# Expert blocks of layer 1 taken in pairs, with one set of table loads and one transposed copy for two blocks

### Which function is being tuned?

```python
gate = gelu(einsum('besd,edf->besf', slots, Wg) + bg)
up = einsum('besd,edf->besf', slots, Wu) + bu
eout = einsum('besf,efo->beso', gate * up, Wd) + bd
...
out = einsum('bns,bso->bno', combine, eout)
...
q, k = l2norm(heads(Wq, bq)), l2norm(heads(Wk, bk))
attn = softmax(where(causal, -10000.0, clip(q @ k.T * SCALE)) / TEMP)
x = x + ((attn @ v) @ Wo.T + bo) * 0.5 * silu(out)
```

### Which lines change?

Two successive blocks 2m and 2m+1 form a pair. The first block's gate and up are copied from `pGU` to an f32 tile `gu_f` in SBUF (EV, VectorE), and the second block's gate and up go to `pGU` then. GC is one entry for both blocks: one load of the Gelu table, two activations, one load back; two products. T makes eight transposes into one PSUM bank, TC one copy of 128x512, and the two down products follow. The ring's units are in the order in which a pair uses them: gate and up of the first block, of the second, then down of both. `main_order` places an entry of a pair at assumed times from its start, pairs being 35 us apart.

```diff
+    def pair(m):
+        return [(0.0, ("GU", 2 * m)), (0.0, ("EV", m)), (11.5, ("GU", 2 * m + 1)),
+                (11.5, ("GC", m)), (21.0, ("T", m)), (21.0, ("TC", m)),
+                (24.0, ("D", 2 * m)), (30.0, ("D", 2 * m + 1))]
     for ent in base:
         out.append(ent)
         now += cost.get(ent[0], 0.0)
-        if wait:
-            ...
-        elif q < 4 * E1 and now >= BLK_US * q + 8.0:
-            out.append(("GU", q))
-            now += 3.9
-            wait = [[now, ("GC", q)], [now + 4.0, ("T", q)], [now, ("TC", q)],
-                    [now + 6.0, ("D", q)]]
-            q += 1
+        if not wait and m < 2 * E1 and now >= 2 * BLK_US * m + 8.0:
+            wait = [(now + dt, ent2) for dt, ent2 in pair(m)]
+            m += 1
+        if wait and now >= wait[0][0]:
+            ent2 = wait.pop(0)[1]
+            out.append(ent2)
+            now += took.get(ent2[0], 0.0)
+            if ent2[0] in ("GU", "T"):
+                out.append(wait.pop(0)[1])
...
+def ring_src(i):
+    m, w = i // 12, i % 12
+    if w < 8:
+        return 2 * m + w // 4, w % 4
+    return 2 * m + (w - 8) // 2, 4 + w % 2
...
 # TensorE
                     elif kind == "GU":
-                        if q >= 1:
-                            tn.wait_ge(s_ht, q)
+                        if q % 2 == 1:
+                            tn.wait_ge(s_gv, m + 1)
+                        elif m >= 1:
+                            tn.wait_ge(s_ht, m)
...
                     elif kind == "T":
-                        tn.wait_ge(s_hq, q + 1)
-                        for i in range(4):
+                        tn.wait_ge(s_hq, 2 * m + 2)
+                        for i in range(8):
...
 # ScalarE
                     elif kind == "GC":
                         tables.use(s, "gelu_and_others")
-                        s.wait_ge(s_wf, 6 * q + 3)
-                        if q >= 2:
-                            s.wait_ge(s_hq, q - 1)
+                        s.wait_ge(s_gv, m + 1)
+                        if m >= 1:
+                            s.wait_ge(s_hq, 2 * m)
                         tables.use(s, "gelu_and_others")
-                        s.activation(gate_sb[q % 2][64:128, :], pGU[0:64, :], ACT.Gelu
+                        s.activation(gate_sb[0][64:128, :], gu_f[0:64, :], ACT.Gelu
+                                     ).then_inc(s_gl, 1)
+                        s.wait_ge(s_wf, 12 * m + 7)
+                        s.activation(gate_sb[1][64:128, :], pGU[0:64, :], ACT.Gelu
                                      ).then_inc(s_gl, 1)
                         tables.use(s, "natural_log_exp_and_others")
...
 # VectorE
+                    elif kind == "EV":
+                        m = ent[1]
+                        v.wait_ge(s_wf, 12 * m + 4)
+                        if m >= 1:
+                            v.wait_ge(s_hq, 2 * m)
+                        v.tensor_copy(gu_f[:], pGU[:]).then_inc(s_gv, 1)
                     elif kind == "TC":
-                        v.wait_ge(s_tq, q + 1)
-                        if q >= 2:
-                            v.wait_ge(s_wf, 6 * (q - 2) + 6)
-                        v.tensor_copy(h1T[q % 2][:], pGU[:].bitcast(BF16)[:, 0:256]
+                        v.wait_ge(s_tq, m + 1)
+                        if m >= 1:
+                            v.wait_ge(s_wf, 12 * m)
+                        v.tensor_copy(h1T[:], pGU[:].bitcast(BF16)[:, 0:512]
                                       ).then_inc(s_ht, 1)
```

More of the change, by code:

```diff
@@ L108, in main_order @@
     cost = {"WO": 4.1, "TL": 3.7, "TT": 0.8, "VP": 4.1, "QP": 3.7, "SS": 0.6, "SC": 0.6, "AV": 0.6}
-    out, now, q, wait = [], 0.0, 0, []
+    out, now, m, wait = [], 0.0, 0, []
+    took = {"GU": 3.9, "D": 1.9, "T": 0.8}
+    def pair(m):
+        return [(0.0, ("GU", 2 * m)), (0.0, ("EV", m)), (11.5, ("GU", 2 * m + 1)),
+                (11.5, ("GC", m)), (21.0, ("T", m)), (21.0, ("TC", m)),
+                (24.0, ("D", 2 * m)), (30.0, ("D", 2 * m + 1))]
     for ent in base:
@@ L112, in main_order @@
         now += cost.get(ent[0], 0.0)
-        if wait:
[L114 to L117, removed]
-        elif q < 4 * E1 and now >= BLK_US * q + 8.0:
-            out.append(("GU", q))
-            now += 3.9
-            wait = [[now, ("GC", q)], [now + 4.0, ("T", q)], [now, ("TC", q)],
-                    [now + 6.0, ("D", q)]]
-            q += 1
+        if not wait and m < 2 * E1 and now >= 2 * BLK_US * m + 8.0:
[7 more added lines that the diff above has]
+                out.append(wait.pop(0)[1])
     out += [w[1] for w in wait]
-    for q in range(q, 4 * E1):
-        out += [(kind, q) for kind in ("GU", "GC", "T", "TC", "D")]
-    return out
+    for m in range(m, 2 * E1):
+        out += [w[1] for w in pair(m)]
+    return out
+def ring_src(i):
[3 more added lines that the diff above has]
+    return 2 * m + (w - 8) // 2, 4 + w % 2
 def build_core_program():
@@ L322, in pre_cast @@
             def pre_cast(g, k):
-                q, w = pre_unit(k) // 6, pre_unit(k) % 6
+                q, w = ring_src(pre_unit(k))
                 g.dma_start(out=w1p_d[k * 128:(k + 1) * 128, :],
@@ L1115, in build_core_program @@
         gate_sb = [zoneX[:, 14336 + i * 512:14848 + i * 512] for i in range(2)]
-        h1 = [zoneX[0:64, 15360 + i * 512:15872 + i * 512] for i in range(2)]
-        h1T = [sbuf(f"h1T{i}", [128, 256], BF16, l1) for i in range(2)]
+        h1 = [g[0:64, :] for g in gate_sb]
+        gu_f = zoneX[:, 15360:16384].bitcast(F32)
+        h1T = sbuf("h1T", [128, 512], BF16, l1)
         eo = [sbuf(f"eo{i}", [128, 512], BF16, l1) for i in range(2)]
@@ L1606, in build_core_program @@
         s_gl = sem("s_gl")
+        s_gv = sem("s_gv")
         s_hq = sem("s_hq")
@@ L1657, in m_pool @@
                         g.wait_ge(s_wf, i - NRING + 1)
-                    q, w = i // 6, i % 6
+                    q, w = ring_src(i)
                     src = w1_in[q * 128:(q + 1) * 128, w * 2048:(w + 1) * 2048]
@@ L1828, in m_pe @@
                         q = ent[1]
-                        e = q // 4
-                        if q >= 1:
-                            tn.wait_ge(s_ht, q)
+                        e, m = q // 4, q // 2
+                        if q % 2 == 1:
+                            tn.wait_ge(s_gv, m + 1)
+                        elif m >= 1:
+                            tn.wait_ge(s_ht, m)
                         for gu in range(2):
@@ L1838, in m_pe @@
                             for gu in range(2):
-                                i = 6 * q + k // 4 * 2 + gu
+                                i = 12 * m + q % 2 * 4 + k // 4 * 2 + gu
                                 if k % 4 == 0:
@@ L1848, in m_pe @@
                     elif kind == "T":
-                        q = ent[1]
-                        tn.wait_ge(s_hq, q + 1)
-                        for i in range(4):
+                        m = ent[1]
+                        tn.wait_ge(s_hq, 2 * m + 2)
+                        for i in range(8):
                             ins = tn.transpose(
                                 pGU[:].bitcast(BF16)[:, i * 64:(i + 1) * 64],
-                                h1[q % 2][:, i * 128:(i + 1) * 128], ident_b[0:64, 0:64])
+                                h1[i // 4][:, i % 4 * 128:(i % 4 + 1) * 128],
+                                ident_b[0:64, 0:64])
                         ins.then_inc(s_tq, 1)
@@ L1857, in m_pe @@
                         q = ent[1]
-                        e, b = q // 4, q % 4
-                        tn.wait_ge(s_ht, q + 1)
+                        e, b, m = q // 4, q % 4, q // 2
+                        tn.wait_ge(s_ht, m + 1)
                         if b == 0:
@@ L1868, in m_pe @@
                         for k in range(4):
-                            i = 6 * q + 4 + k // 2
+                            i = 12 * m + 8 + q % 2 * 2 + k // 2
                             if k % 2 == 0:
@@ L1874, in m_pe @@
                                     pE[nn * 64:(nn + 1) * 64, :],
-                                    h1T[q % 2][:, k * 64:(k + 1) * 64],
+                                    h1T[:, q % 2 * 256 + k * 64:q % 2 * 256 + (k + 1) * 64],
                                     unit(i)[:, (k % 2) * 1024 + nn * 512:
@@ L2040, in m_dve @@
                     elif kind == "GC":
-                        q = ent[1]
-                        v.wait_ge(s_gl, q + 1)
-                        v.wait_ge(s_wf, 6 * q + 4)
-                        if q >= 2:
-                            v.wait_ge(s_tq, q - 1)
-                        v.tensor_mul(h1[q % 2][:], gate_sb[q % 2][64:128, :],
-                                     pGU[64:128, :]).then_inc(s_hq, 1)
-                    elif kind == "TC":
-                        q = ent[1]
-                        v.wait_ge(s_tq, q + 1)
-                        if q >= 2:
-                            v.wait_ge(s_wf, 6 * (q - 2) + 6)
```

(23 more changed lines are left out.)

### What did one profiled run look like?

How to read it: one execution, slowest core, us unless ns; L and a number is a source line. 1 busy time by engine, 2 the same in 40 slices (tenths; PEclk the granted TensorE clock), 3 DMA queues, 4 the chain that set the end, 5 groups by cost and what they waited for, 6 DMA issues and landing times.

```text
span 3280.6 us, 47248 instructions; the slowest of 8 cores (3199.0 to 3280.6 us)
## 1 busy us (share of the span) xinstructions
PE 2608.2 (80%) x17474; PEld 1519.8 (46%) x17474; DVE 944.8 (29%) x1352; ACT 1041.3 (32%) x1252; POOL 896.4 (27%) x1135
## 2 busy tenths in 40 slices
PE   2999978689879998965965688886777777777887
PEld 1777746466557776743743343332222222222333
DVE  4213421122223311110127652223222223223225
ACT  3111111011111111100117532335556566767432
POOL 2031044345435554542612100111111111111110
PEclk9999989899889999987987898888788878888898
DMA  9998693978997699499959734889998889999998
GB/s 194 238 176 133 133 201 66 208 121 159 145 151 140 114 178 146 99 180 119 163 174 313 189 89 74 152 166 171 200 178 169 172 170 176 180 181 197 186 190 282
DMA packets 222639, 547.51 MB, mean 167 GB/s; under 512 B 71969, under 2 KB 90177, under 8 KB 220370
## 3 DMA queue, kind: packets, MB, share of 16 engines
q0 software_dynamic: 160768, 392.78, 70.9%
q1 hardware_dynamic: 61650, 151.70, 14.1%
HBM read 1160.60 MB, written 132.65 MB: 394 GB/s over the span
## 4 chain that ended last, share of the span: by engine, by line
PE 59%; DMA 16%; ACT 7%; issue 5%; another core or an unknown queue 4%; DVE 4%; DVEq 2%; ACTq 1%; POOL 1%; SPq 0%; POOLq 0%
PE pG L683 11%; PE pU L683 11%; PE pY L699 10%; DMA w_e<-wpk,gidx 9%; PE m_pa L1773 3%; PE m_pgu L1842 3%; PE m_pe L1873 2%; ACT L49 2%; PE m_pa L1794 2%; ACT zoneB L1931 2%; PE m_pav L1817 2%; DMA ring<-w_in 2%; PE m_pa L1745 2%; PE t_pc L2118 2%
## 5 line engine op out<-in xcount | busy, mean ns | idle before, releaser
L935 POOL DMA_INDIRECT w_e<-wpk,gidx x552 | 551.9, 1000 | 642.3 <-PE pU L683 356.9
L683 PE MATMUL pG<-xT,w_e 128*128 128x256 bf16 x2944 | 391.3, 291 | 171.6 <-DMA w_e<-wpk,gidx 166.9
L715 ACT ACTIVATE sl<-pG 128x512 bf16<-128x512 f32 x248 | 148.1, 597 | 1194.9 <-PE pG L683 1050.8
L699 PE MATMUL pY<-w_e,hb 128*128 128x512 bf16 x1984 | 472.4, 381 | 24.1 <-DVE hb L723 20.9
L723 DVE TENSOR_TENSOR hb<-sl,pU 128x512 bf16<-128x512 bf16 x248 | 170.4, 687 | 1087.9 <-PE pU L683 1019.1
L683 PEld LDWEIGHTS pG<-xT,w_e 128*128 128x128 bf16 x2944 | 301.8, 104 | 265.9 <-issue 188.5
L1663 POOL DMA_DIRECT2D ring<-w_in x308 | 163.4, 538 | 917.7 <-PE m_pe L1873 493.7
L683 PE MATMUL pU<-xT,w_e 128*128 128x256 bf16 x2944 | 367.5, 280 | 0.0
L1931 ACT ACTIVATE zoneB<-m_pa 128x1024 bf16<-128x1024 f32 (+1 forms) x320 | 277.3, 896 | 241.3 <-PE m_pa L1794 239.5
L683 PEld LDWEIGHTS pU<-xT,w_e 128*128 128x128 bf16 x2944 | 297.2, 101 | 43.8
L699 PEld LDWEIGHTS pY<-w_e,hb 128*128 128x128 bf16 x1984 | 194.4, 98 | 208.1 <-issue 28.3
(11 more groups left out here) (245 smaller groups left out, 2739.7 us busy)
## 6 DMA issues: line engine op xcount, KB each, us to landing
ring<-w_in POOLq DMA_DIRECT2D x308, 512.0 KB, 11.1
w1p_d<-w_in POOLq DMA_DIRECT2D x76, 512.0 KB
ring<-w1p_d POOLq DMA_DIRECT2D x76, 512.0 KB, 9.3
ys_d<-yo SPq DMA_DIRECT2D x46, 512.0 KB
w_e<-wps POOLq DMA_DIRECT2D x24, 512.0 KB
xs_d<-zrow SPq DMA_DIRECT2D x1, 11776.0 KB, 39.5
xg<-xs_d SPq DMA_DIRECT2D x23, 512.0 KB
w_e<-wpk,gidx POOLq DMA_INDIRECT x552
```

The lines of the kernel that those rows point to most:

```text
L683: ins = tn.matmul(pb[st % 2][:, i2 * TT:(i2 + 1) * TT], w_e[:, a:a + 128], rhs(u, k), start=(k == 0), stop=(k == NCH - 1))
L699: ins = tn.matmul(pY[tt][:, nn * 512:(nn + 1) * 512], hb[(u * 8 + c) % 3][:, k2 * TT + tt * 128: k2 * TT + tt * 128 + 128], w_e[:, w0 + k2 ...
L935: g.indirect_dma_start(out=w_e[:, c * CKW + i * 2048:c * CKW + (i + 1) * 2048], out_offset=None, in_=wpk_in, in_offset=bass.IndirectOffset ...
```

### What were the times without the change?

| what | value |
|---|---|
| median of 3 runs | 3280.63 us |
| profiled execution, its own time | 3282.13 us |
| its span on the slowest core (core 0) | 3280.6 us |
| spans of the other cores | 3199.0 to 3253.9 us |
| mean granted clock of TensorE, core 0 | 0.894 |
| TensorE matmul busy | 2608.2 us (80%) |
| ScalarE busy | 1041.3 us (32%) |
| VectorE busy | 944.8 us (29%) |
| DMA, mean over the span | 167 GB/s |

### What happened to the run time?

The edit saved 2.6% of the run time.

The changed kernel takes 3195.99 us (median of 4 executions, 3193.84 to 3276.49) against 3279.93 us before (4 executions, 3276.43 to 3286.16): 84 us less, ratio 0.974 with a 95% interval of 0.9721 to 0.9759. The three others lie within 3193.84 to 3196.69 us, with a median of 3195.3 us.

What follows compares the result with a forecast made beforehand. Weight stream and TensorE's in-order queue were taken as near their limits. Savings of 26 + 38 = 64 us gross, capped by the stream at 64 us, were halved to 32 us: 3248 us, 8 times in 10 between 3220 and 3283.

Steps and rivals of the forecast that it cites:

- bound by the weight stream and by TensorE's in-order queue together: From 2040 to 2900 us the stream (DMA share 0.91, 174 GB/s) waits for slots TensorE frees late; TensorE idles 213 us.
- The shared table loads: ScalarE in the blocks: one of two pairs of loads goes, 82 us; half of their 52 us of the chain, 26 us.
- TensorE's waits for the product and for the transposed copy: TensorE's queue in the blocks: waits of 42.4 + 34.3 us come half as often, some 38 us less at most.
- The cap: Weight stream, 2040 to 2900 us: at 188 GB/s its bytes take 796 us instead of 860, so 64 us at most.
- I take half of the cap: Weight stream: TensorE still frees slots in bursts, so the stream pauses at times; 32 us off, 3248 us.
- The new copy of gate and up out of PSUM: VectorE: 32 copies of 128x512 f32 at 0.69 us, 22 us; busy 247 of 860 us, so off the path.
- The way to the other side: Ring: two gate-and-up sets fill eight slots; stream pauses once per pair, 32 us more, 3312 us; slower by over 0.3%: 0.14.

### Why was the prediction right in direction and wrong in size?

The main cause of the 84 us: TensorE takes its entries in order, and in the expert stage it waited 275.6 us for other engines and now waits 150.8 us. So it frees the slots of the weight ring earlier, and the weight stream, which had paused for some 7% of the stage (DMA share 0.93, 176 GB/s), shows no pause any more (1.02, 189 GB/s). The same bytes at the new rate fit the stage: 1208.3 us x 176/189 is 1125 us, and 1122.9 us was measured. That is a check of the figures and no second proof; the proof is that three quite different edits, each of which takes away waits of TensorE, shorten the stage in the same way.

Two things of the blocks were varied one by one. One is the list's manner. In the old one each entry takes a gap of its own among the attention's entries, so another entry stands between gate and up and the Gelu. In the new one the Gelu stands directly behind gate and up, the copy directly behind the transposes, and transposes and down product further behind. The other is the table loads. By the stage's length, on core 0 and as the mean of the eight cores of the same execution:

| blocks | list | table loads in the blocks | stage, core 0, us | mean of 8 cores, us |
|---|---|---|---|---|
| single (before) | old manner | 128 | 1208.3 | 1204.6 |
| single | old, only the Gelu and product moved directly behind gate and up | 128 | 1132.1 | 1136.9 |
| single | new manner | 128 | 1134.2 | 1131.5 |
| single | old manner | 0 (Identity for Gelu) | 1139.2 | 1142.1 |
| pairs | old manner | 128 (64 put back) | 1154.0 | 1156.6 |
| pairs | old manner | 64 | 1128.0 | 1120.4 |
| pairs | new manner | 128 (64 put back) | 1151.0 | 1137.6 |
| pairs | new manner (the change) | 64 | 1122.9 | 1116.5 |
| pairs | new manner | 0 (Identity for Gelu) | 1105.6 | 1103.7 |

By the means, pairing by itself gives 48 us; the shared table loads give another 36 us with the list's old manner and 21 us with the new one; the new manner gives 19 us where the loads are put back and 4 us where they are shared. Core 0 alone says 54, 26, 28, 3 and 5 us, so single terms are known to some 16 us. The new manner alone, on unpaired blocks, would have given 73 us, and the Gelu and product directly behind gate and up, one line, 68 us. So no part is the only cause: each removes waits of TensorE, and the nearer the stream is to its full rate, the more of a saving only turns into waits on the stream. Which of pairing's own parts (fewer hand-overs of product and copy, the ring's order, the places that a pair's entries get by being paired) brings its 48 us was not tried. The fewer hand-overs can't be most of it: with pairs in the old manner and the loads put back, the waits for product and copy fell from 85.5 to 71.8 us only.

Point by point:

- That the stage is bound by the weight stream and by TensorE's in-order queue together: right. After the change the ring's DMA leads the chain (28.8%, before 5.6%), and every edit that took waits off the queue shortened the stage.
- The shared table loads save half of the loads' share of the chain, 26 us: the size came out, but no reason was given for the half, so that is in part luck. With 64 loads put back behind the second Gelu of each pair the time rose by 25 us (3220.7 against 3195.3 us) and the stage by 28 us on core 0 and 21 us in the mean; with the list in the old manner the same loads cost 26 and 36 us of the stage. What returned was the wait for ScalarE's exponentials (66.9 to 108.8 us). The Trainium skill, page "ScalarE: Activation LUTs", section "What ACT_TABLE_LOAD costs", gives about 1283 ns for a load, and the trace agrees (1283 ns, mean of 129). It adds a drain of about 1380 ns for each switch. In the kernel before, at a place read in the timeline, the Gelu begins 0.01 us after the load's end (2108.16 + 1.28 against 2109.45), so there the measurement shows the load and no drain behind it.
- TensorE's waits for the product and for the transposed copy come half as often, 38 us less at most: wrong in size and in mechanism. They fell by 67.2 us in all their rows (85.5 to 18.3 us), but not by being halved: with the pairs kept and the list in the old manner they are 71.7 us. With single blocks and the Gelu moved directly behind gate and up, the product's wait fell from 42.4 to about 2 us. Such a wait is what is left when the list's distance between two entries is shorter than the work of the other engines. The prediction did not look at the list's places at all, though the diff changes them.
- The cap, that the stream at its full rate would save 64 us at most: too low. It took 188 GB/s as the full rate and the stretch behind 2900 us as full. The changed kernel streams at 190 GB/s from 2040 to 2900 us and at 195 GB/s from 2900 to 3100 us, so 860 x (1 - 174/190) = 72 us were there to win in the first stretch, and by an estimate from the same rows 314 x (1 - 188/195) = 11 us in the "full" one.
- "I take half of the cap", 32 us, because TensorE would still free slots in bursts and the stream would pause at times: the step that failed, and most of the miss (32 us of 52; the rest is the cap). There was no measurement behind the half. The DMA share is 1.03 in both stretches and not between 0.91 and 1.01; the pauses that the prediction kept are not there.
- The new copy of gate and up out of PSUM is off the path: right (32 x 0.691 = 22.1 us, VectorE busy 281 of 860 us, and no row of TensorE's waits names it).
- The way to the other side, that two sets of gate and up fill the eight slots and the stream pauses once per pair: it did not happen. With pairs TensorE waits for the stream more (78.4 against 20.7 us), but while the stream shows no pause.
- Not in the prediction: TensorE's matmuls took 18.0 us less, at a granted clock of 0.88 against 0.85 in the stage, where TensorE had less idle time ahead of its work. With pairs alone (old manner, loads put back) it is 18.6 us of the 54 us already.

The direction and the two bounds were thus right, the way in which the waits would shrink was not, and the size is 84 us where 32 us had been said.

### What carries over to other kernels?

Where engines walk one common list, look first at where each entry stands: with an entry of another chain ahead of the Gelu, TensorE waited 42.4 us for the product, and moving the Gelu and product directly behind gate and up took 68 us off the stage (mean of the cores). That is more than pairing the blocks without sharing the loads (48 us), though less than the whole change (88 us). Where a stream is just not full, take its full rate as the estimate for any change that removes clearly more waits than the pauses amount to; here that would have said 64 us from the rows of before, still 20 us short, as the rate behind 2900 us could be exceeded. And don't add up the gains of several changes: by the same mean, no load at all in single blocks 63 us, the Gelu moved 68 us, pairs alone 48 us, and the change, which has pairs, the Gelu moved and half of the loads, 88 us. A wait that disappears from the profile while the time stays has usually moved: compare the sum of the waits and not the rows. In the changed kernel and in the same kernel with its list in the old manner the sum is 229.2 us, while the row of the waits on the ring is 68.8 us in one and 16.0 us in the other.

### What did the runs show of the hardware?

The rate at which the weight stream runs with a DMA share of 1 or more is not one number. Over the whole stage, with the same 376 units, it was 189 GB/s at a share of 1.02 on core 0 in the changed kernel and 192 GB/s at 1.03 in the same kernel without table loads; the other cores show 189 to 192 and 191 to 195 GB/s. In the kernel before it was 188 GB/s at 1.01 from 2900 to 3180 us, and in the changed one 195 GB/s at 1.03 from 2900 to 3100 us. TensorE's mean granted clock in the stage went from 0.85 to 0.88 while its busy share rose from 75% (910.6 of 1208.3 us) to 79% (892.6 of 1122.9 us); from 2040 to 2900 us, where TensorE was idle for 213 us before and 184 us after, it was 0.83 before and 0.87 after. Executions of one kernel can lie 1% apart: 3165.47 to 3195.61 us for the pairs in the old manner, against 3193.84 to 3196.69 us for the changed kernel. Whether the kernel or the chip makes that difference was not tried.
